# Second expert stage: upward products with stationary weights, and first weights loaded per tile

## The diff under test

In `up`, a block of 128 x 128 weights is now the stationary operand and the tile's 128 transposed rows stream, so that the hidden values come out already transposed, with hidden units on partitions. `turn_hidden`, its PSUM banks and ACT's copy `keep_hidden` go; the gelu writes `ht` directly. `b1` is laid out as one column per 128 hidden units and broadcast along the free dimension. The first weights are no longer loaded at once: four places of 128 x 1024 float32 (512 KB) each take the weights of one tile's expert. The first two are asked for as soon as the table of owners is there, ahead of the rows of tiles 0 and 1; two more follow these; the weights of tile t+4 are asked for when `up` of tile t is done, on the queue that also loads the rows. `down` moves one tile earlier in PE's order.

```diff
@@ attention_second, the late loads
-            sp.wait_ge(unit_done.sem, unit_done.at(last, max(final.find("K", 1) + final.find("V", 1)) + 1))
-            sp.dma_start(T["w1_1"][:, :], D_["W1"]).then_inc(T["w_late"], 16)
...
-            sp.dma_start(T["b1_1"][:, :], D_["b1"].to_broadcast((P, E * F1))).then_inc(T["w_late"], 16)
+            sp.dma_start(T["b1_1"][:, :], D_["b1"]).then_inc(T["w_late"], 16)
@@ experts_second
-    w1, b1, b2 = T["w1_1"], T["b1_1"], T["b2_1"]
+    w1, b1, b2 = [T[f"w1_1_{m}"] for m in range(STAGES)], T["b1_1"], T["b2_1"]
...
+        def load_w1(t):
+            expert = sp.value_load(owner_i[0:1, t:t + 1], min_val=0, max_val=E - 1)
+            sp.dma_start(w1[t % STAGES][:, :], D_["W1"][:, bass.ds(expert * (DK * F1), DK * F1)]).then_inc(w1_staged[t % STAGES], 16)
+
         sp.wait_ge(tiles_ready, 1)
+        for t in range(2):
+            load_w1(t)
         firsts = [find_first(t) for t in range(2)]
         sp.wait_ge(T["dispatched"][1], 16 * 2 * B)
         for s in range(2):
...
-        with sp.Fori(0, TILES // 2 - 1) as i:
-            for s in range(2):
-                next_rows(i, s)
+        for t in range(2, STAGES):
+            load_w1(t)
+        for t in range(TILES - 2):
+            next_rows(*divmod(t, 2))
+            if t + STAGES < TILES:
+                sp.wait_ge(up_done.sem, up_done.at(t // 2, t % 2 + 1))
+                load_w1(t + STAGES)
...
         def up(i, s):
-            expert = owners[2 * i + s]
+            t = 2 * i + s
+            pe.wait_ge(w1_staged[t % STAGES], w1_before[t % STAGES] + 16 * (t // STAGES + 1))
             wait(pe, xt_ready, i, s + 1)
             wait(pe, b1_added, i, s - 1)
-            for k in range(DK):
-                ins = nc.tensor.matmul(ps[2 + s][:, :], xt[s][:, k, :],
-                                       w1[:, bass.ds(expert * (DK * F1) + k * F1, F1)], start=k == 0, stop=k == DK - 1)
+            for f in range(NF):
+                for k in range(DK):
+                    ins = nc.tensor.matmul(ps[2 + s][:, f * P:(f + 1) * P], w1[t % STAGES][:, k * F1 + f * P:k * F1 + (f + 1) * P],
+                                           xt[s][:, k, :], start=k == 0, stop=k == DK - 1)
             ins.then_inc(up_done.sem, 1)
-
-        def turn_hidden(i, s):
-            wait(pe, gelu_done, i, s + 1)
-            wait(pe, ht_ready, i, s - 1)
-            for f in range(NF):
-                ins = nc.tensor.transpose(ps[4 + s][:, f * P:(f + 1) * P], hg[s][:, f * P:(f + 1) * P], T["ident"][:, :])
-            ins.then_inc(h_turned.sem, 1)
...
             up(*divmod(t, 2))
             if t + 1 < TILES:
                 find_owner(t + 1)
-            if t == 0:
-                turn(0, 1)
-                continue
-            turn_hidden(*divmod(t - 1, 2))
-            if t + 1 < TILES:
                 turn(*divmod(t + 1, 2))
-            if t > 1:
-                down(*divmod(t - 2, 2))
-        turn_hidden(*divmod(TILES - 1, 2))
-        for t in range(TILES - 2, TILES):
-            down(*divmod(t, 2))
+            if t:
+                down(*divmod(t - 1, 2))
+        down(*divmod(TILES - 1, 2))
...
-            nc.scalar.activation(hg[s][:, :], hb[s][:, :], ACT.Gelu_apprx_tanh).then_inc(gelu_done.sem, 1)
-
-        def keep_hidden(i, s):
-            wait(act, h_turned, i, s + 1)
             wait(act, down_done, i, s - 1)
-            nc.scalar.copy(ht[s][:, :, :].rearrange("p f s -> p (f s)"), ps[4 + s][:, :]).then_inc(ht_ready.sem, 1)
+            nc.scalar.activation(ht[s][:, :, :], hb[s][:, :, :], ACT.Gelu_apprx_tanh).then_inc(gelu_done.sem, 1)
...
-            nc.vector.tensor_tensor(hb[s][:, :], ps[2 + s][:, :], b1[:, bass.ds(expert * F1, F1)],
+            nc.vector.tensor_tensor(hb[s][:, :, :], ps[2 + s][:, :].rearrange("p (f s) -> p f s", f=NF),
+                                    b1[:, bass.ds(expert * NF, NF)].unsqueeze(2).to_broadcast((P, NF, P)),
                                     ALU.add).then_inc(b1_added.sem, 1)
```

More of the change, by code:

```diff
@@ L30 @@
 F0, F1 = 1024, 512
+STAGES = 4
 WIDE = (D + 1, D + 1)
@@ L2422, in back @@
     def back(k, q):
-        tile = T["w1_1"] if k else T["xn"]
+        tile = T["second_rows"] if k else T["xn"]
         return tile[0:S, q * QUARTER:(q + 1) * QUARTER]
@@ L2469, in experts_second @@
     xt = [sb(f"xt{s}", [P, DK, P]) for s in range(2)]
-    hb = [sb(f"hb{s}", [P, F1]) for s in range(2)]
-    hg = [sb(f"hg{s}", [P, F1]) for s in range(2)]
+    hb = [sb(f"hb{s}", [P, NF, P]) for s in range(2)]
     ht = [sb(f"ht{s}", [P, NF, P]) for s in range(2)]
@@ L2475, in experts_second @@
     rows_in = [nc.alloc_semaphore(f"{nm}rows_in{s}") for s in range(2)]
+    w1_staged = T["w_in"] + [nc.alloc_semaphore(f"{nm}w1_staged{m}") for m in range(2, STAGES)]
+    w1_before = [16 * E, 16 * E] + [0] * (STAGES - 2)
     y_out = [nc.alloc_semaphore(f"{nm}y_out{s}") for s in range(2)]
@@ L2478, in experts_second @@
     up_done, b1_added = Counted(nc, nm + "up_done", 2), Counted(nc, nm + "b1_added", 2)
-    gelu_done, h_turned = Counted(nc, nm + "gelu_done", 2), Counted(nc, nm + "h_turned", 2)
-    ht_ready, down_done = Counted(nc, nm + "ht_ready", 2), Counted(nc, nm + "down_done", 2)
+    gelu_done, down_done = Counted(nc, nm + "gelu_done", 2), Counted(nc, nm + "down_done", 2)
     y_ready = Counted(nc, nm + "y_ready", 2)
@@ L2541, in tensor @@
     def tensor(pe):
-        for k in (x_turned, up_done, h_turned, down_done):
+        for k in (x_turned, up_done, down_done):
             k.credit(pe)
@@ L2560, in up @@
         def up(i, s):
-            expert = owners[2 * i + s]
+            t = 2 * i + s
+            pe.wait_ge(w1_staged[t % STAGES], w1_before[t % STAGES] + 16 * (t // STAGES + 1))
             wait(pe, xt_ready, i, s + 1)
             wait(pe, b1_added, i, s - 1)
-            for k in range(DK):
-                ins = nc.tensor.matmul(ps[2 + s][:, :], xt[s][:, k, :],
-                                       w1[:, bass.ds(expert * (DK * F1) + k * F1, F1)], start=k == 0, stop=k == DK - 1)
+            for f in range(NF):
+                for k in range(DK):
+                    ins = nc.tensor.matmul(ps[2 + s][:, f * P:(f + 1) * P], w1[t % STAGES][:, k * F1 + f * P:k * F1 + (f + 1) * P],
+                                           xt[s][:, k, :], start=k == 0, stop=k == DK - 1)
             ins.then_inc(up_done.sem, 1)
-        def turn_hidden(i, s):
-            wait(pe, gelu_done, i, s + 1)
-            wait(pe, ht_ready, i, s - 1)
-            for f in range(NF):
-                ins = nc.tensor.transpose(ps[4 + s][:, f * P:(f + 1) * P], hg[s][:, f * P:(f + 1) * P], T["ident"][:, :])
-            ins.then_inc(h_turned.sem, 1)
         def down(i, s):
             expert = owners[2 * i + s]
-            wait(pe, ht_ready, i, s + 1)
+            wait(pe, gelu_done, i, s + 1)
             wait(pe, y_ready, i, s - 1)
             for f in range(NF):
-                ins = nc.tensor.matmul(ps[6 + s][:, 0:D], ht[s][:, f, :],
+                ins = nc.tensor.matmul(ps[4 + s][:, 0:D], ht[s][:, f, :],
                                        down_weights(f, expert), start=f == 0, stop=f == NF - 1)
@@ L2591, in tensor @@
                 find_owner(t + 1)
-            if t == 0:
-                turn(0, 1)
-                continue
-            turn_hidden(*divmod(t - 1, 2))
-            if t + 1 < TILES:
-                turn(*divmod(t + 1, 2))
-            if t > 1:
-                down(*divmod(t - 2, 2))
-        turn_hidden(*divmod(TILES - 1, 2))
-        for t in range(TILES - 2, TILES):
-            down(*divmod(t, 2))
+                turn(*divmod(t + 1, 2))
+            if t:
+                down(*divmod(t - 1, 2))
+        down(*divmod(TILES - 1, 2))
     def scalar(act):
-        for k in (xt_ready, gelu_done, ht_ready):
+        for k in (xt_ready, gelu_done):
             k.credit(act)
@@ L2615, in gelu @@
             wait(act, b1_added, i, s + 1)
-            wait(act, h_turned, i, s - 1)
-            nc.scalar.activation(hg[s][:, :], hb[s][:, :], ACT.Gelu_apprx_tanh).then_inc(gelu_done.sem, 1)
-        def keep_hidden(i, s):
-            wait(act, h_turned, i, s + 1)
             wait(act, down_done, i, s - 1)
-            nc.scalar.copy(ht[s][:, :, :].rearrange("p f s -> p (f s)"), ps[4 + s][:, :]).then_inc(ht_ready.sem, 1)
+            nc.scalar.activation(ht[s][:, :, :], hb[s][:, :, :], ACT.Gelu_apprx_tanh).then_inc(gelu_done.sem, 1)
         last = TILES // 2 - 1
         keep_rows(0, 0)
+        keep_rows(0, 1)
         gelu(0, 0)
-        keep_rows(0, 1)
-        keep_hidden(0, 0)
+        keep_rows(1, 0)
         gelu(0, 1)
-        keep_rows(1, 0)
         with act.Fori(1, last) as i:
-            keep_hidden(i - 1, 1)
+            keep_rows(i, 1)
             gelu(i, 0)
-            keep_rows(i, 1)
-            keep_hidden(i, 0)
+            keep_rows(i + 1, 0)
             gelu(i, 1)
-            keep_rows(i + 1, 0)
-        keep_hidden(last - 1, 1)
```

(29 more changed lines are left out.)

## The program it belongs to

```python
# xr: 1600 tokens x 256; W1: 8 x 256 x 512; W2: 8 x 512 x 256
probs = jax.nn.softmax(xr @ routing_weights, axis=-1)
top_vals, top_idx = jax.lax.top_k(probs, 2)
gates = jnp.sum(jax.nn.one_hot(top_idx, 8) * top_vals[..., None], axis=1)
hmid = jax.nn.gelu(jnp.einsum('th,ehd->etd', xr, W1) + b1[:, None, :])
y = jnp.einsum('etd,edo->eto', hmid, W2) + b2[:, None, :]
out = jnp.einsum('te,eto->to', gates, y)
# around it: x = x + jnp.tanh(g_ffn[1]) * out, with xr the layer norm of x
```

## Where the time went without the edit

| what | value |
|---|---|
| time, median of 3 (lowest to highest) | 1462.42 us (1462.33 to 1463.84) |
| the profiled execution, its span | 1489.2 us |
| busy in the span: PE, DVE, ACT, POOL | 87%, 58%, 55%, 30% |
| 1300 to 1310 us: PE busy, granted clock, DMA share | 1.01 us, 0.50, 0.05 |
| 1310 to 1320 us: the same | 3.52 us, 0.50, 0.25 |
| 1320 to 1340 us: the same | 17.18 us, 0.83, 0.09 |
| 1380 to 1400 us: the same | 20.00 us, 1.00, 0.22 |
| 1400 to 1420 us: the same | 20.00 us, 1.00, 0.21 |
| 1460 to 1489 us: the same | 0.00 us, 0.55, 0.68 |

### One profiled run, no edit

One profiled execution on the slowest core, in us unless ns is written; L12 is line 12 of the kernel. 1 busy time (PEld: TensorE's weight loads), 2 busy tenths in 40 slices (PEclk: granted clock), 3 DMA queues, 4 the chain that ended last, 5 costly groups with the idle time before them and its releaser, 6 DMA issues. The chain is left out here.

```text
span 1489.2 us, 35357 instructions
## 1 busy us (share of the span) xinstructions
PE 1299.5 (87%) x10336; PEld 1012.5 (68%) x10336; DVE 865.2 (58%) x2869; ACT 821.1 (55%) x2242; POOL 448.6 (30%) x825
## 2 busy tenths in 40 slices
PE   5898889888449999979999999999999999459991
PEld 3666666666338888868777787878787877336661
DVE  4766566566335645687666767667666767322223
ACT  3887677777335655576555645565555655223332
POOL 6425554454312342530012121121312121322221
PEclk9999999999769999999999999999999999769996
DMA  7943133230043542410000000000000014312215
GB/s 223 365 133 112 54 112 101 68 112 12 12 136 131 198 141 105 122 37 24 12 13 23 11 12 11 14 20 12 23 11 23 0 40 171 125 39 62 64 61 146
DMA packets 45829, 115.03 MB, mean 77 GB/s; under 512 B 9048, under 2 KB 29208, under 8 KB 42044
## 3 DMA queue, kind: packets, MB, share of 16 engines
q1 hardware_dynamic: 38080, 97.26, 20.0%
q0 software_dynamic: 7168, 14.99, 3.1%
q10 hardware_dynamic: 480, 1.64, 0.4%
HBM read 70.42 MB, written 47.65 MB: 79 GB/s over the span
## 5 line engine op out<-in xcount | busy, mean ns | idle before, releaser
L844 ACT COPY b_prob_t<-b_ps_t 128x300 f32<-128x300 f32 x256 | 103.8, 406 | 150.7 <-PE b_ps_t L728 149.0
L836 ACT ACTIVATE b_prob<-b_prob,b_low 100x361 f32<-100x361 f32 x256 | 153.4, 600 | 20.0 <-DVE b_low L984 19.5
L1592 ACT ACTIVATE a_prob<-a_prob,a_low 100x361 f32<-100x361 f32 x256 | 153.3, 601 | 0.2 <-DVE a_low L1735 0.2
L660 PE MATMUL b_ps_p<-b_context_part,b_wk_part 128*128 128x362 f32 x768 | 150.1, 338 | 0.4 <-DVE b_keys_lo L915 0.4
L666 PE MATMUL b_ps_p<-b_wv_part,b_context_part 128*128 128x512 f32 (+1 forms) x576 | 149.7, 404 | 0.0
L1600 ACT COPY a_prob_t<-a_ps_t 128x300 f32<-128x300 f32 x256 | 97.5, 407 | 91.9 <-PE a_ps_t L1494 77.5
L984 DVE CUSTOM_DVE_ANT_0 b_prob<-b_ps_s,b_mask_bias 100x361 f32<-100x361 f32 x256 | 124.7, 531 | 38.3 <-PE b_ps_s L716 18.4
L1735 DVE CUSTOM_DVE_ANT_0 a_prob<-a_ps_s,a_mask_bias 100x361 f32<-100x361 f32 x256 | 121.4, 531 | 33.1 <-PE a_ps_s L1484 24.1
L728 PE MATMUL b_ps_t<-ident,b_prob 100*128 100x100 f32 x768 | 118.5, 263 | 12.8 <-ACT b_prob_t L844 9.7
L660 PEld LDWEIGHTS b_ps_p<-b_context_part,b_wk_part 128*128 128x128 f32 x768 | 125.3, 189 | 1.3 <-DVE b_keys_lo L915 0.7
L728 PEld LDWEIGHTS b_ps_t<-ident,b_prob 100*128 100x128 f32 x768 | 78.2, 142 | 59.4 <-issue 40.1
(11 more groups left out here) (307 smaller groups left out, 2641.9 us busy)
## 6 DMA issues: line engine op xcount, KB each, us to landing
rows_in<-zero SPq DMA_DIRECT2D x44, 514.0 KB, 6.1
w<-in_c_fc SPq DMA_DIRECT2D x8, 1024.0 KB, 7.0
w<-in_c_proj SPq DMA_DIRECT2D x8, 1024.0 KB, 5.7
a_context<-in_ctx SPq DMA_DIRECT2D x16, 361.0 KB, 3.6
b_context<-in_ctx SPq DMA_DIRECT2D x16, 361.0 KB
rows_in<-rows_in SPq DMA_DIRECT2D x8, 514.0 KB, 5.4
f_xe<-rows_in SPq DMA_DIRECT2D x8, 514.0 KB
f_xe<-rows_in SPq DMA_DIRECT2D x32, 128.5 KB
```

Source lines behind the costliest of these rows:

```text
L660: ins = nc.tensor.matmul(bank[:, 0:LN2], w_parts["k"][a][:, k, t * P:(t + 1) * P], cx_parts[s][b][:, k, :], start=m == 0, stop=m == DK * l ...
L836: nc.scalar.activation(prob[0:S, k, 0:L], prob[0:S, k, 0:L], ACT.Exp, bias=low[0:S, k:k + 1], scale=-1.0, accum_out=total[0:S, k:k + 1]).t ...
L1592: nc.scalar.activation(prob[0:S, k, 0:L], prob[0:S, k, 0:L], ACT.Exp, bias=low[0:S, k:k + 1], scale=-1.0, accum_out=total[0:S, h:h + 1]).t ...
```

## A guess before measuring

The prediction took TensorE to bound the tiles and summed -10 us (tiles), +4 us (start) and -1 us (drain) to -7 us, giving 1455 us, range 1444 to 1479 us.

## Timing with the edit

The edit saved 0.9% of the run time.

| | before | after |
|---|---|---|
| time, median of 6 | 1463.0 us | 1448.2 us |
| lowest to highest | 1462.33 to 1464.2 us | 1445.04 to 1457.25 us |
| ratio, 95% interval | | 0.991 [0.9887, 0.9933] |
| the profiled execution | span 1489.2 us | span 1455.5 us, time 1457.25 us |

The change makes the kernel 14.8 us faster, about 1%, with more scatter than before. The two spans can't be set against each other as they stand: in the profiled execution of before the first attention, which the change doesn't touch, ran longer, and the second attention's first product starts at 617.9 us there and at 591.1 us after. So stretches of the last stage are compared, measured from the router's last scatter. The profiled execution of after is the slowest of its six, 9 us above their median: what its trace shows lost between tiles is more than a typical execution loses.

What follows compares the result with a forecast made beforehand.

Steps and rivals of the forecast that it cites:

- a weight load hides behind 128 columns: Upward products on TensorE: sixteen at about 0.115 us, 1.84 us; a tile of 3.79 us, about 10 us less over 32 tiles.
- The pace that the forecast held against it: Upward products on TensorE: at the router's 0.144 us per load at most, up would take 2.30 us.
- the start is 4 us later: Start of the tiles: rows of tiles 0 and 1 queue behind 1 MB of weights and two more issues, 4 us later.
- the drain at the end gains perhaps 1 us: End of the tiles: the drain becomes perhaps 1 us shorter.
- the sum of -7 us: Whole kernel: -10 for the tiles, +4 for the start, -1 for the drain.
- the loads keep up: Weight loads, 512 KB more per tile: four tiles of slack, and a 361 KB load lands in 3.6 us.
- the stores, at 2.4 us each, have room below 3.79 us: Indirect stores of the tiles: one after the other at 2.4 us each, they fit within a tile of 3.79 us.
- the strongest case for a slower kernel: All tiles: rows and indirect stores land late behind weights, 4.5 us per tile, about 1479 us; slower was given 0.33.

## Looking back

### Why the prediction was right in its direction, and too small

**Main cause.** The kernel became 14.8 us faster (1463.0 to 1448.2 us) because TensorE, which sets the pace of the 32 tiles, needs 3.73 us for one instead of 4.10 us: four transposes of the hidden values, 0.43 us, are gone, and the sixteen shorter upward products cost only 0.06 us more than the four long ones. With four transposes per tile put back on TensorE the tile was 4.17 us and the kernel took 1459.24 us, 11.0 us more. With the new products but all first weights loaded once, as before (and picked by the tile's number, which leaves out the choice by owner), it took 1441.8 us; with the new loading but the old products 1462.97 us, as before. So the gain is owed to the new products and the order that goes with them, and the loading takes part of it back.

**The forecast that a weight load hides behind 128 columns, so that the upward products take 1.84 us, a tile 3.79 us, and the tiles 10 us less in all.** Right, and slightly too dear. A product of 128 columns with its own weight load took 0.111 us, between the pure streaming pace of 0.107 us and the 0.115 us that was assumed; 31 steps x 0.37 us are 11.5 us. The pace that the forecast held against it, 0.144 us per load from sixteen of the router's loads, mixes two levels of the clock: eight ran at a granted clock of 1.00 (2.4 GHz) and took 0.91 us in all, 0.114 us each, and eight ran at 0.50 (1.2 GHz) and took 1.41 us. The Trainium skill, "TensorE: Matmul & The Clock Gate", section "LDWEIGHTS (loading the stationary operand)", gives the load's time as the columns over 1.2 in nanoseconds, 107 ns for 128 columns. The trace agrees with it as a pace and not as a length: a single load is on record for 0.192 us, but the records overlap, and sixteen pairs of load and product follow each other at 0.111 us.

**The forecast that the start is 4 us later, because the rows of tiles 0 and 1 queue behind 1 MB of weights.** The size was near (3.0 us: 4.97 us before and 7.95 us after from the router's last scatter to the first transposes), the mechanism wrong. The rows came 2.20 us after their request, against 2.04 us before; the request waits for the router's scatter to land, and that got slower beside the two loads: 5.75 us instead of 2.93 us from the scatter's issue to the request. With the new products and no loads beside it the same stretch was 2.90 us.

**The forecast that the drain at the end gains perhaps 1 us.** This term was mis-sized, and with a term that the sum of -7 us left out it is where the sum fell short. `down` follows `up` one tile earlier, so the pipeline is one tile shorter: from the last transposes of rows to the last store 10.21 us with the new products alone, against 13.66 us before, 3.45 us. The term left out is what lengthened the tiles of before beyond 4.10 us: 133.39 us from the first turn to the last, where 31 x 4.10 us are 127.1 us; with the new products alone 31 steps took 115.63 us, which is 31 x 3.73 us. Of these 6.3 us the first three steps lost 2.7 us, at a granted clock of 0.50 for longer than in that run (10.7 against 4.6 us after the first turn), and two later steps lost 1.5 and 1.6 us because rows came late once each. The late clock and these two late rows did not occur with the old products and the new loads (128.87 us), so how much of the 6.3 us is owed to the new order is not settled. A check by times: with the transposes put back, the tile being 0.07 us longer than before, the new order was still 3.7 us faster than the old order with the same loads (1459.24 and 1462.97 us); corrected for 31 x 0.07 us the order, and ACT's copy that went with it, is worth about 6 us.

**The forecast that the loads keep up, and that the stores, at 2.4 us each, have room below 3.79 us.** The first half was right: the weights land in 3.9 us with four tiles of slack. The second half failed. The stores go one after the other, and a step takes the landing plus about 0.74 us (one that went out at 1360.83 us landed 2.6 us later, and the next went out at 1364.18 us). At 2.4 us that is 3.2 us, at 3.0 us it is the whole tile of 3.73 us. Beside the weights' traffic the twenty steps from store 6 to store 26 took 84.1 us in the profiled execution, 4.2 us each, with landings of up to 4.7 us; the aims follow the stores in POOL's order and the requests for rows wait for the aims, so rows came late and most tiles from turn 14 on took 3.8 to 4.9 us. With a quarter of the bytes in as many loads the stores landed in 2.4 us and all tiles took 3.73 us. That lateness was the mechanism of the strongest case for a slower kernel (4.5 us per tile, 1479 us); it did occur, but in half of the tiles and smaller than the gain. In all the loading costs 6.4 us, the difference of 1448.2 and 1441.8 us: 3.0 us of it is the start, and the remaining 3.4 us, by difference, what late stores cost a typical execution. In the profiled one, the slowest, they cost 6.3 us, and 2.7 us more went in the first three steps at the lower clock. The same traffic cost nothing in all under the old products (1462.97 against 1463.04 us): a store every 4.10 us leaves room for landings of 3.36 us, and they took a median of 3.1 us, with single ones of up to 5.0 us.

Put together, from one profiled execution each and the medians: 11.5 us less by the shorter tile, 3.45 us by the drain and 6.3 us by the lengthened tiles of before make 21.2 us, the measured gain of the new products alone; 3.0 us more at the start and 3.4 us by late stores leave 14.8 us. The sum had -10, -1, nothing, +4 and nothing in these places. It came as near as it did partly by luck: the late stores, which it put at nothing, offset 3.4 us of the 8.7 us of gain that it missed in the drain and in the tiles of before.

The Trainium skill, "DMA: Bandwidth & Descriptors", section "Queues, rings and completion order", says that a DMA engine takes turns between the queues at the size of a packet, and that the write of a semaphore lands only after that engine's earlier writes of all queues. Either would lengthen a store beside the weights; no run here tells them apart.

What stays open: the changed kernel's times scatter over 12 us (1445.04 to 1457.25 us). If late stores differ in number, or the clock in when it rises, from one execution to the next, that would do it, but only the slowest one was profiled; this is argued, not shown.

### What to carry to other kernels

Put the weights in the stationary place when the streaming result would have to be transposed anyway: the price here was 0.06 us for the shorter products against 0.43 us for the transposes. When the engine that sets the pace gets faster, work out the next chain's step from its parts (landing plus 0.74 us here), and ask what the change's own traffic does to it: 2.4 us had room at 3.73 us, about 3.5 us (4.2 less 0.74) had not. A change that costs nothing alone (0.1 us less with the loads under the old products) can cost several us beside one that uses up the slack (6.4 us here, of which 3.4 us are put down to the slack).

### What was not expected of the hardware

A scatter of 128 rows landed in a median of 2.4 us without weight loads (3.8 us at the longest before, 3.1 us with the new products alone). Beside loads of 512 KB its median was 2.9 us with the change, and single ones took up to 4.7 us, at a DMA share of only 0.62 to 0.73; a quarter of the bytes, at a share of 0.37, left it at 2.4 us, 3.3 us at the longest. A scatter of the router's rows slowed in the same way: it landed in 2.7 us without and in 5.6 us with two such loads beside it.
